# Pair loop of a gated delta-rule layer: turned norms and turned keys in PSUM banks of their own, and another order of VectorE's reads

## The chip, the cores and the metric

One Trainium2 chip, eight cores. Every core runs the same program on its own share of the data and exchanges nothing with the others. The metric is the device time of the slowest core in microseconds (us), the median of several runs.

## What is computed

`reference` has two layers. The first, on `x` of shape (4, 512, 128), is the one that the change touches. It has 16 heads of width 64:

```
h = silu(causal_depthwise_conv4(rmsnorm(x)))
q, k, v = h @ q_w, h @ k_w, h @ v_w          # per head; q and k divided by their norms
alpha = sigmoid(h @ alpha_w + alpha_b)       # a decay per key channel
beta  = sigmoid(h @ beta_w + beta_b)         # one per head and token
for each token t:
    s = s * alpha_t                          # state, 64 x 64 per head
    u = k_t @ s
    s = s + beta_t * outer(k_t, v_t - u)
    y_t = q_t @ s
y = x + (rmsnorm_per_head(y) @ out_w) * gate(x)
y = y + gated feed-forward of rmsnorm(y)
```

The second part is a two-layer transformer with local attention (window 64) and a gated feed-forward on the result. The change doesn't touch it.

## The kernel before, in words

A core takes one of the four sequences and one half of it: 512 tokens, of which the first 128 only warm the state up (`LEAD`). Stage a makes `hT`. Stage b is the recurrence. The end of stage b and stage d are the rest. All matrices are fp32.

Stage b works on head pairs, `HP` = 8 of them, two heads to the 128 partitions. `step(b)`, for b = 0 to 7, does three things at once, woven by hand into one fixed order for each engine:

- the **levels** of pair b: six doubling levels that build the decayed products of keys and queries inside blocks of 64 tokens, and the inverse of the triangular matrix of the delta rule. `level(b, l)` on TensorE writes the PSUM tile `lv` (two banks). VectorE masks that into `em` (`take_level`) and grows `kq` by the next decay products (`grow_kq`). GpSimd grows `kr` and `tot` (`grow_kr`) and adds to `mt` (`add_m`). The inverse is improved by `times_t` (TensorE, into `wk`), `copy_y` (ScalarE), `t_times` (TensorE, into `wk` again), `take_t` (VectorE) and `turn_t` (a transpose on VectorE).
- the **chain** of pair b-1: eight blocks, one after another. For block s: the state is read by `chain_x(s)` into `xo`, VectorE subtracts (`take_x(s)`), `chain_u(s)` multiplies by the inverse into `cu`, ScalarE copies (`copy_u`), `chain_s(s)` gives the state's update, VectorE takes it (`take_s(s)`, which writes `st`), and `chain_o(s)` adds the output. `take_o` reads the outputs.
- the **preparation** of pair b+1: `prep_q`, `prep_k`, `prep_a`, `prep_ssq`, `prep_v` (projections and sums of squares, all into the one bank `pj`). `norms` on VectorE makes the reciprocals, the small tile `bk`, and then spreads beta over norm squared over 128 x 512 in `bk2`. `scale_v` reads the values out of `pj`. `prep_bb` turns `bk2` on TensorE (four 128 x 128 transposes) into `pj`. `scale_alpha` multiplies that by alpha. `start_kq` makes the first `kq` of the next pair, for which `level(b+1, 0)` waits.

At the end of a step, for pair b-1, `turn_y` turns the normalised output into `pj`, ScalarE copies it, `project` multiplies by `out_w` into `pj`, and VectorE adds that to `acc` (`add_out`). Last in the step comes `turn_k(b)`: the keys are turned into `pj`, ScalarE copies them (`copy_k_rows`) to `kh`, which `chain_s` of the next step reads.

PSUM has eight banks: `pj` 1, `lv` 2, `wk` 2, `xo` 2, `cu` 1. So `pj` is shared, in the order of one step, by q, k, alpha, the sums of squares, v, the turned norms (`bb`), the turned y, the projection and the turned keys. Each waits until the one before has been read. In a step the order on TensorE around the change is: `level(b, 0)`, `chain_u(b, 0)`, `prep_q(b+1)`, `chain_s(b, 0)`, `level(b, 1)`, ...; later `chain_x(6)`, `t_times(4)`, `chain_u(6)`, `prep_bb`, `chain_s(6)`, `chain_o(6)`, `times_t(5)`, `chain_x(7)`, `turn_y`, `chain_u(7)`, `t_times(5)`, `chain_o(7)`, `project`, `turn_k(b)`. In step 7 there is nothing more to prepare. `keep_busy` matmuls stand in those places, and the keys of pair 7 are turned in the middle of the step.

Every engine executes its own list in order. A wait stops everything behind it on that engine. Lines used below: L396 `chain_x`, L410 `chain_u`, L422 `chain_s`, L452 `level`, L467 `times_t`, L484 `t_times`, L494 `turn_k`, L500 `prep_q`, L538 `prep_v`, L547 `prep_bb`, L566 `project`; on VectorE L991 and L994 `take_s`, L1005 `take_x`, L1016 `take_level`, L1031 `grow_kq`, L1058 `take_t`, L1046 `turn_t`, L1078 `add_out`, L1092 the spread of the norms, L1099 `scale_v`, L1107 `scale_alpha`, L1113 and L1118 `start_kq`; on GpSimd L1302 `grow_kr`.

## Time and profile before

| | |
|---|---|
| median of 3 runs | 432.71 us (429.97 to 436.74) |
| the profiled execution's own time | 432.48 us |
| span of its slowest core (core 4) | 430.7 us |
| busy share of that span | TensorE 86%, VectorE 65%, ScalarE 39%, GpSimd 36% |
| mean granted TensorE clock, core 4 | 0.965 |

The span runs from the first to the last instruction. The own time is the metric for that same execution, 1.8 us more. A busy share is an average over stages with different limits, so it names no bound by itself. Steps 2 to 6 take 32.2 us each in this trace. Step b is counted from `level(b, 0)`.

### The profile page before, as it was taken

The page shows a single profiled execution, that of the slowest core. Times are in us where ns is not written, and L with a number is a line of the kernel's source. Part 1 is how long each engine was busy: PE and PEld are TensorE (multiplying, and loading weights), DVE is VectorE, ACT ScalarE, POOL GpSimd, SP SyncE. Part 2 cuts the span into 40 slices and gives each one's busy share as a digit, 9 for nine tenths or more (in the row PEclk, how much of TensorE's full clock was granted, in tenths as well). Part 3 has the DMA queues.
Part 4 walks back from the last instruction along what each step waited for, and adds up shares of the span by engine and source line. Part 5 has one row for each costly group of instructions (what it writes and reads, how often), then busy time and mean ns, then how long its engine had stood idle before and what let it go on. Part 6 is the DMA issues. An engine that isn't in the chain of part 4 may idle for free. (4 is left out here: it accounts for less than half of the span.)

```text
span 430.7 us, 15236 instructions; the slowest of 8 cores (424.7 to 430.7 us)
## 1 busy us (share of the span) xinstructions
PE 369.6 (86%) x6586; PEld 279.4 (65%) x6586; DVE 280.3 (65%) x570; ACT 165.9 (39%) x342; POOL 157.0 (36%) x229
## 2 busy tenths in 40 slices
PE   2769889889889889889889889989998698987895
PEld 2346768768758758758758757864664575646754
DVE  4348676786776876876876876644557664495634
ACT  3433434144235235235235211321324563644733
POOL 1418656675365365365365364400102100021020
PEclk9988999899999999999999999978999999998998
DMA  6883000000000000000000000000001010010100
GB/s 156 258 266 117 5 3 3 3 4 3 3 2 6 2 4 3 3 2 5 2 3 4 4 2 3 4 4 0 2 0 25 2 26 2 1 25 2 27 2 18
DMA packets 8726, 10.76 MB, mean 25 GB/s; under 512 B 1194, under 2 KB 6740, under 8 KB 8660
## 3 DMA queue, kind: packets, MB, share of 16 engines
q1 hardware_dynamic: 8660, 9.79, 8.2%
q8 instruction: 52, 0.85, 0.8%
q14 instruction: 14, 0.11, 0.1%
HBM read 8.53 MB, written 0.20 MB: 20 GB/s over the span
## 5 line engine op out<-in xcount | busy, mean ns | idle before, releaser
L467 PE MATMUL b_wk<-b_td,b_em 64*64 64x64 f32 x1280 | 47.6, 223 | 2.9 <-DVE b_em L1016 2.6
L845 ACT ACTIVATE b_ysb<-b_wk 128x512 f32<-128x512 f32 x40 | 23.9, 597 | 67.9 <-PE b_wk L467 67.9
L467 PEld LDWEIGHTS b_wk<-b_td,b_em 64*64 64x64 f32 x1280 | 42.4, 137 | 5.6 <-DVE b_em L1016 4.4
L1288 POOL TENSOR_TENSOR b_mt<-b_mt,b_em 128x192 f32<-128x192 f32 x48 | 39.5, 823 | 14.0 <-DVE b_em L1016 13.9
L1016 DVE TENSOR_TENSOR b_em<-b_lv,w_masks 128x512 f32<-128x512 f32 x48 | 32.7, 681 | 11.0 <-PE b_lv L452 10.5
L452 PE MATMUL b_lv<-b_kq,b_kr 64*64 64x64 f32 x1536 | 36.4, 226 | 4.0 <-issue 1.9
L484 PE MATMUL b_wk<-b_ysb,b_tT 64*64 64x64 f32 x1024 | 38.2, 221 | 0.1
L1302 POOL TENSOR_TENSOR b_kr<-b_kr,b_tot 128x256 f32<-128x256 f32 x40 | 26.9, 672 | 29.8 <-PE b_lv L452 29.8
L2071 POOL TENSOR_TENSOR d_qx<-d_qx,d_qc 128x512 f32<-128x512 f32 x6 | 7.6, 1270 | 78.6 <-DVE d_qx L1925 78.6
L452 PEld LDWEIGHTS b_lv<-b_kq,b_kr 64*64 64x64 f32 x1536 | 29.8, 136 | 9.1 <-DVE b_kq L1031 5.2
L484 PEld LDWEIGHTS b_wk<-b_ysb,b_tT 64*64 64x64 f32 x1024 | 33.8, 134 | 2.1 <-ACT b_ysb L845 1.0
L841 ACT ACTIVATE b_us<-b_cu 64x128 f32<-64x128 f32 x56 | 15.1, 270 | 51.7 <-PE b_cu L410 51.5
L1031 DVE TENSOR_TENSOR b_kq<-b_kq,b_tot 128x512 f32<-128x512 f32 x40 | 31.9, 798 | 0.2
L1058 DVE TENSOR_TENSOR b_td<-b_td,b_wk 128x256 f32<-128x256 f32 x32 | 13.4, 418 | 20.5 <-PE b_wk L484 20.5
L1302 POOL TENSOR_TENSOR b_kr<-b_kr,b_al 128x256 f32<-128x256 f32 x8 | 6.8, 845 | 54.4 <-PE b_lv L452 54.4
L410 PEld LDWEIGHTS b_cu<-b_xsb,b_tT 64*64 64x64 f32 x196 | 15.0, 134 | 15.4 <-DVE b_xsb L1005 15.4
L994 DVE SCALAR_TENSOR_TENSOR b_st<-b_st,b_totc,b_cu 128x64 f32<-128x64 f32 x42 | 11.3, 268 | 20.2 <-PE b_cu L422 20.2
L396 PE MATMUL b_xo<-b_st,b_kq 64*128 64x64 f32 x196 | 21.5, 296 | 3.2 <-DVE b_st L994 3.1
L410 PE MATMUL b_cu<-b_xsb,b_tT 64*64 64x64 f32 x196 | 20.7, 225 | 3.1 <-DVE b_xsb L1005 3.1
L1046 DVE STREAM_TRANSPOSE b_tT<-b_td 128x512 f32<-128x512 f32 x32 | 22.6, 708 | 0.6
L1849 ACT ACTIVATE d_ex<-d_pb,d_low,d_rn 128x128 f32<-128x128 f32 x48 | 17.4, 470 | 10.2 <-DVE d_low L1951 10.2
L422 PE MATMUL b_cu<-b_us,b_kh 64*64 64x64 f32 x196 | 18.7, 237 | 1.6 <-ACT b_us L841 1.6
(299 smaller groups left out, 863.9 us busy)
## 6 DMA issues: line engine op xcount, KB each, us to landing
w_wqkv<-in_wqkv_dram SPq DMA_DIRECT2D x2, 768.0 KB
d_vs<-d_vs SPq DMA_DIRECT2D x8, 130.0 KB, 2.3
w_ff<-in_ff_w_dram SPq DMA_DIRECT2D x3, 256.0 KB, 4.3
w_w<-in_w_dram SPq DMA_DIRECT2D x2, 341.0 KB
w_wv<-in_v_w_dram SPq DMA_DIRECT2D x1, 512.0 KB, 6.1
w_wo<-in_out_w_dram SPq DMA_DIRECT2D x1, 512.0 KB, 10.5
w_awo<-in_wo_dram SPq DMA_DIRECT2D x2, 256.0 KB
w_wqka<-in_k_w_dram SPq DMA_DIRECT2D x1, 448.0 KB, 7.6
```

What stands on the lines that cost most here:

```text
L396: mm = nc.tensor.matmul(xo[:, h, s * Q:(s + 1) * Q], kq[p][rows(h), s * C:(s + 1) * C], st[rows(h), :], start=True, stop=True)
L410: mm = nc.tensor.matmul(cu[r, h * DK:(h + 1) * DK], tT[p % 2][r, h, cols(c)], rhs, start=True, stop=True)
L422: mm = nc.tensor.matmul(cu[rows(h), P:P + DK], kh[p % 2][r, c, rows(h)], us[r, h, :], start=True, stop=True)
L452: mm = nc.tensor.matmul(out, kr2[b % 2][rows(h), c * C + q * Q:c * C + (q + 1) * Q], halves(w, c * 2 * C + 3 * q * Q, n, True, Q, [(1 - 2 ...
L467: mm = nc.tensor.matmul(wk[r, h, cols(c)], em[r, e_slot(l, h), cols(c)], td[b % 2][r, h, cols(c)], start=True, stop=True)
L484: mm = nc.tensor.matmul(wk[r, h, cols(c)], t, y, start=True, stop=True)
L845: nc.scalar.activation(ysb[:, :, :], wk[:, :, 0:TC], ACT.Copy).then_inc(y_copy.sem, 1)
L1016: nc.vector.tensor_tensor(halves(em, e_slot(l, 0) * TC, n, True, TC, [TC, 4]), view(lv, 0, [[256, 4], [n, 128 // n], [1, n]]), view(masks, ...
L1031: nc.vector.tensor_tensor(v, v, first_products(l, n), ALU.mult).then_inc(kq_up.sem, 1)
L1046: nc.vector.transpose(tT[b % 2][:, :, :].rearrange("p h n -> p (h n)"), td[b % 2][:, :, :].rearrange("p h n -> p (h n)")).then_inc(tT_up.s ...
L1288: nc.gpsimd.tensor_tensor(v, v, halves(em, (e_slot(l, 0) + 1) * TC + Q, n, True, TC - Q, [2 * TC, 2]), ALU.add).then_inc(mt_up.sem, 1)
L1302: nc.gpsimd.tensor_tensor(v, v, second_products(l, n), ALU.mult).then_inc(kr_up.sem, 1)
```

## The change

- `turn_k(b)` goes from the end of step b to step b+1, between `level(b+1, 0)` and `chain_u(b+1, 0)`, and for b < 7 into the first bank of `wk` in place of `pj`. It waits for the last `take_t` of pair b (`t_up`) and no longer for `add_out`. `copy_k_rows` reads that bank, and `times_t(b+1, 1)` waits for the copy.
- `prep_bb` writes the second bank of `lv` in place of `pj`. It waits for `take_level(b, 5)` (`lvl_done`) and no longer for `scale_v`.
- `turn_y` waits only for `scale_v`, and `prep_q` for `add_out` of the step before (or `scale_v`), since the keys and norms have left `pj`.
- VectorE's order: `take_x(1)` ahead of `start_t`; `norms` split, with its three small operations where they were, then `take_s(5)`, then the spread (`spread_norms`), then `take_level(5)`; `take_x(6)` ahead of `grow_kq(5)`; `turn_t(4)` and `take_s(6)` ahead of `scale_v` and `scale_alpha`.

No instruction is added or taken away; some are moved, and some write or read another bank.

```
--- before.py
+++ after.py
@@ -318,6 +318,8 @@
 
         q_bank, k_bank, a_bank, v_bank = (
             lambda b, own=own: pj if b else own for own in (wk[:, 0, :], wk[:, 1, :], xo[:, 1, :], lv[:, 0, :]))
+        k_rows_bank = lambda b: wk[:, 0, :] if b < LP else pj
+        bb_bank = lv[:, 1, :]
         beta_bank, gate_bank = cu, xo[:, 0, :]
 
 
@@ -459,6 +461,8 @@
                 pe.wait_ge(lvl_done.sem, lvl_done.at(0, b, l + 1))
                 if l == 1:
                     pe.wait_ge(t_start.sem, t_start.at(0, b))
+                    if b:
+                        pe.wait_ge(kh_copy.sem, kh_copy.at(0, b - 1))
                 else:
                     pe.wait_ge(t_up.sem, t_up.at(0, b, l - 1))
                 for c in range(NC):
@@ -486,17 +490,20 @@
 
             def turn_k(b):
                 pe.wait_ge(kr_up.sem, kr_up.at(0, b))
-                if b > 1:
-                    pe.wait_ge(acc_done.sem, acc_done.at(0, b - 1 if b < LP else b - 2))
+                if b < LP:
+                    pe.wait_ge(t_up.sem, t_up.at(0, b))
                 else:
-                    pe.wait_ge(kab_done.sem, kab_done.at(0, b + 1))
+                    pe.wait_ge(acc_done.sem, acc_done.at(0, b - 2))
                 for c in range(NC):
-                    mm = nc.tensor.transpose(pj[:, tile(c)], kr2[b % 2][:, tile(c)], ident[:, :])
+                    mm = nc.tensor.transpose(k_rows_bank(b)[:, tile(c)], kr2[b % 2][:, tile(c)], ident[:, :])
                 mm.then_inc(kh_mm.sem, 1)
 
 
             def prep_q(b):
-                pe.wait_ge(kh_copy.sem, kh_copy.at(0, max(b - 2, -1)))
+                if b > 3:
+                    pe.wait_ge(acc_done.sem, acc_done.at(0, b - 3))
+                elif b:
+                    pe.wait_ge(bv_done.sem, bv_done.at(0, b - 1))
                 nc.tensor.matmul(q_bank(b)[:, LEAD:], wqka[:, 0, b, :], hT[:, 0, LEAD:], start=True, stop=True).then_inc(q_mm.sem, 1)
 
             def prep_k(b):
@@ -542,16 +549,16 @@
 
                 pe.wait_ge(norm_steps.sem, norm_steps.at(0, b))
                 if b:
-                    pe.wait_ge(bv_done.sem, bv_done.at(0, b))
+                    pe.wait_ge(lvl_done.sem, lvl_done.at(0, b - 1))
                 for c in range(NC):
-                    mm = nc.tensor.transpose(pj[:, tile(c)], bk2[:, c, :], ident[:, :])
+                    mm = nc.tensor.transpose(bb_bank[:, tile(c)], bk2[:, c, :], ident[:, :])
                 mm.then_inc(bb_mm.sem, 1)
 
             def turn_y(b):
 
                 pe.wait_ge(y_norm.sem, y_norm.at(0, b))
                 if b + 2 < HP:
-                    pe.wait_ge(kab_done.sem, kab_done.at(0, b + 2))
+                    pe.wait_ge(bv_done.sem, bv_done.at(0, b + 2))
                 elif b < LP:
                     pe.wait_ge(kh_copy.sem, kh_copy.at(0, LP))
                 elif b == LP:
@@ -575,11 +582,12 @@
 
                 level(b, 0)
                 if b:
+                    turn_k(b - 1)
                     chain_u(b, 0)
                 if more:
                     prep_q(b + 1)
                 else:
-                    pe.wait_ge(kh_copy.sem, kh_copy.at(0, b - 1))
+                    pe.wait_ge(acc_done.sem, acc_done.at(0, LP - 2))
                     keep_busy(pj, T)
                 if b:
                     chain_s(b, 0)
@@ -669,8 +677,6 @@
                     chain_o(b, 7)
                 if b > 1:
                     project(b - 1)
-                if more:
-                    turn_k(b)
 
             def turn_last_keys():
 
@@ -890,7 +896,7 @@
 
             def copy_k_rows(b):
                 act.wait_ge(kh_mm.sem, kh_mm.at(0, b))
-                nc.scalar.activation(kh[b % 2][:, :, :], pj[:, :].rearrange("p (c d) -> p c d", d=P),
+                nc.scalar.activation(kh[b % 2][:, :, :], k_rows_bank(b)[:, :].rearrange("p (c d) -> p c d", d=P),
                                      ACT.Copy).then_inc(kh_copy.sem, 1)
 
             def step(b):
@@ -1087,6 +1093,10 @@
                 dve.wait_ge(norm_steps.sem, norm_steps.at(0, b, 2))
                 heads = slice(b * 2, b * 2 + 2)
                 nc.vector.tensor_tensor(bk[:, :, :], beta[:, 0, :, heads], r[:, 1], ALU.mult).then_inc(norm_steps.sem, 1)
+
+            def spread_norms(b):
+
+                r = rn[b % 3]
                 dve.wait_ge(norm_steps.sem, norm_steps.at(0, b, 3))
                 dve.wait_ge(bb_mm.sem, bb_mm.at(0, b - 1))
                 nc.vector.tensor_tensor(
@@ -1104,7 +1114,7 @@
             def scale_alpha(b):
                 dve.wait_ge(bb_mm.sem, bb_mm.at(0, b))
                 dve.wait_ge(alpha_done.sem, alpha_done.at(0, b))
-                nc.vector.tensor_tensor(ka[:, :], pj[:, :], al[:, :], ALU.mult).then_inc(kab_done.sem, 1)
+                nc.vector.tensor_tensor(ka[:, :], bb_bank[:, :], al[:, :], ALU.mult).then_inc(kab_done.sem, 1)
 
             def start_kq(b):
 
@@ -1125,9 +1135,9 @@
                 if b:
                     take_s(b, 0)
                 start_tT(b)
+                if b:
+                    take_x(b, 1)
                 start_t(b)
-                if b:
-                    take_x(b, 1)
                 take_level(b, 1)
                 grow_kq(b, 1)
                 if b:
@@ -1162,21 +1172,22 @@
                 turn_t(b, 3)
                 if more:
                     norms(b + 1)
+                if b:
+                    take_s(b, 5)
+                if more:
+                    spread_norms(b + 1)
                 take_level(b, 5)
                 if b > 1:
                     invert_y(b - 1)
                 if b:
-                    take_s(b, 5)
+                    take_x(b, 6)
                 grow_kq(b, 5)
-                if b:
-                    take_x(b, 6)
                 take_t(b, 4)
+                turn_t(b, 4)
+                if b:
+                    take_s(b, 6)
                 if more:
                     scale_v(b + 1)
-                turn_t(b, 4)
-                if b:
-                    take_s(b, 6)
-                if more:
                     scale_alpha(b + 1)
                 if b:
                     take_x(b, 7)
@@ -1197,7 +1208,7 @@
             dve.wait_ge(beta_sig, 1)
             nc.vector.tensor_tensor(beta[:, 0, :, :], bs[:, :, :], view(columns, spans["live"].start, [[1, NC], [0, H]]), ALU.mult).then_inc(beta_done, 1)
             dve.wait_ge(beta_done, 1)
-            for prepare in (norms, scale_v, scale_alpha, start_kq):
+            for prepare in (norms, spread_norms, scale_v, scale_alpha, start_kq):
                 prepare(0)
             dve.wait_ge(wts["m_in"], 16 * wts["m_loads"])
             for b in range(HP):

```

## Rows read from the trace of the kernel before

**Rows 1.** All cores: span and mean granted TensorE clock.

```profile
core 0: 426.5 us, clock 0.977
...
core 4: 430.7 us, clock 0.965
```

**Rows 2.** Table of stretches, core 4: stretch, length, busy time by engine, PEclk.

```profile
83.00:86.40 3.40, 3.25 (x46) 2.83 (x46) 1.50 (x4) 0.00 (x0) 3.40 (x11) 0.51 0.00 0
185.80:218.00 32.20, 28.45 (x692) 23.21 (x691) 24.06 (x50) 11.88 (x25) 16.34 (x22) 1.00 0.01 3
```

**Rows 3.** TensorE's waits over steps 3 to 6 (121.4 to 250.2): total, times, longest.

```profile
PE b_pj L547 <- DVE b_bv L1099: 4.0, 4, 1.0
PE b_pj L494 <- DVE acc L1078: 3.8, 4, 1.0
```

**Rows 4.** Timeline of TensorE, step 5 into 6: start, length, instruction, idle before.

```profile
206.95 0.22 PE L422 MATMUL b_cu<-b_us,b_kh 64*64 64x64 f32 x1
...
208.84 0.33 PE L396 MATMUL b_xo<-b_st,b_kq 64*128 64x64 f32 x2 [0.53 <-DVE b_st L994]
...
215.59 0.91 PE L566 MATMUL b_pj<-b_yT,w_wo 128*128 128x384 f32 x2
...
217.47 0.63 PE L494 MATMUL b_pj<-ident,b_kr 128*128 128x128 f32 x4 [0.96 <-DVE acc L1078]
...
219.71 0.33 PE L422 MATMUL b_cu<-b_us,b_kh 64*64 64x64 f32 x4
```

**Rows 5.** Timeline of VectorE, the second half of step 5.

```profile
207.12 0.69 DVE L1092 TENSOR_TENSOR b_bk<-b_bk,b_rn 128x512 f32<-128x512 f32 x1
207.84 0.69 DVE L1016 TENSOR_TENSOR b_em<-b_lv,w_masks 128x512 f32<-128x512 f32 x1
...
208.55 0.24 DVE L994 SCALAR_TENSOR_TENSOR b_st<-b_st,b_totc,b_cu 128x64 f32<-128x64 f32 x1
208.70 1.05 DVE L1031 TENSOR_TENSOR b_kq<-b_kq,b_tot 128x512 f32<-128x512 f32 x1
209.67 0.27 DVE L1005 TENSOR_TENSOR b_xsb<-b_bv,b_xo 64x128 f32<-64x128 f32 x1
210.41 0.42 DVE L1058 TENSOR_TENSOR b_td<-b_td,b_wk 128x256 f32<-128x256 f32 x1 [0.46 <-PE b_wk L484]
210.75 0.68 DVE L1099 TENSOR_TENSOR b_bv<-b_pj,b_bk 128x512 f32<-128x512 f32 x1
211.35 0.70 DVE L1046 STREAM_TRANSPOSE b_tT<-b_td 128x512 f32<-128x512 f32 x1
212.51 0.28 DVE L994 SCALAR_TENSOR_TENSOR b_st<-b_st,b_totc,b_cu 128x64 f32<-128x64 f32 x1 [0.47 <-PE b_cu L422]
212.71 0.68 DVE L1107 TENSOR_TENSOR b_ka<-b_pj,b_al 128x512 f32<-128x512 f32 x1
213.88 0.29 DVE L1005 TENSOR_TENSOR b_xsb<-b_bv,b_xo 64x128 f32<-64x128 f32 x1 [0.48 <-PE b_xo L396]
...
214.67 0.68 DVE L1118 TENSOR_TENSOR b_kq<-b_ka,b_kr 128x512 f32<-128x512 f32 x1
...
215.98 0.42 DVE L1058 TENSOR_TENSOR b_tT<-b_tT,b_wk 128x256 f32<-128x256 f32 x1
...
216.79 0.53 DVE L1078 TENSOR_TENSOR acc<-acc,b_pj 128x384 f32<-128x384 f32 x1
```

**Rows 6.** Timeline of VectorE at the heads of steps 1, 2 and 6.

```profile
59.75 0.21 DVE L991 COPY b_st<-b_cu 128x64 f32<-128x64 f32 x1
...
91.29 0.21 DVE L991 COPY b_st<-b_cu 128x64 f32<-128x64 f32 x1
...
218.79 0.69 DVE L1016 TENSOR_TENSOR b_em<-b_lv,w_masks 128x512 f32<-128x512 f32 x1 [1.47 <-PE b_lv L452]
...
220.15 0.21 DVE L991 COPY b_st<-b_cu 128x64 f32<-128x64 f32 x1
```

**Rows 7.** Timeline of GpSimd, head of step 6.

```profile
222.95 0.74 POOL L1302 TENSOR_TENSOR b_kr<-b_kr,b_tot 128x256 f32<-128x256 f32 x1
```

More of the change, by code:

```diff
@@ L577, in step @@
                 if b:
+                    turn_k(b - 1)
                     chain_u(b, 0)
@@ L671, in step @@
                     project(b - 1)
-                if more:
-                    turn_k(b)
             def turn_last_keys():
@@ L1164, in step @@
                     norms(b + 1)
+                if b:
+                    take_s(b, 5)
+                if more:
+                    spread_norms(b + 1)
                 take_level(b, 5)
@@ L1168, in step @@
                 if b:
-                    take_s(b, 5)
+                    take_x(b, 6)
                 grow_kq(b, 5)
-                if b:
-                    take_x(b, 6)
                 take_t(b, 4)
-                if more:
-                    scale_v(b + 1)
                 turn_t(b, 4)
@@ L1179, in step @@
                 if more:
+                    scale_v(b + 1)
                     scale_alpha(b + 1)
@@ L1199, in _ @@
             dve.wait_ge(beta_done, 1)
-            for prepare in (norms, scale_v, scale_alpha, start_kq):
+            for prepare in (norms, spread_norms, scale_v, scale_alpha, start_kq):
                 prepare(0)
```

33 lines of the change are left out of this document (21 added, 12 removed).

## The prediction, made before the changed kernel was run

> **What bounds the kernel now.** I read the cores first. The slowest, core 4, has a span of 430.7 us, 4.2 us more than core 0, at a lower clock [rows 1]. All cores run the same program, so those 4.2 us are no property of the pair loop. Where one piece of them comes from can be seen: in 3.4 us of step 1 core 4 was granted 0.51 of the clock, which is the 1.2 GHz level, while the steady step 5 has 1.00, or 2.4 GHz [rows 2].
>
> Then the table of stretches. In step 5 (32.2 us) TensorE is busy 28.45 us and VectorE 24.06 us [rows 2]. Neither is full, though TensorE's share counts matmul ends that overlap. So the question is who waits for whom. TensorE's list of waits over four steps is led by two: the turned norms (L547) wait for `scale_v`, 4.0 us in 4 times, and the turned keys (L494) wait for `add_out`, 3.8 us in 4 times [rows 3]. Both are waits for the one bank `pj`, not for data. They matter because of what is queued behind them: behind L547 stand `chain_s(6)` and `times_t(5)`; behind L494 stands `level(b+1, 0)`, the first work of the next step, while VectorE idles 1.47 us for it [rows 6].
>
> Last the timeline of VectorE. State number 5 (L994) is taken at 208.55, though the last of `chain_s(5)` began at 206.95 and takes 0.22: it stood behind the spread of the norms and the mask of level 5. TensorE then idled 0.53 us for that state [rows 4, 5].
>
> **The change, step by step.** I lay step 5 out again with the new order. Durations are those of the rows, counted from the start of one instruction to the start of the next on VectorE where they follow without a gap.
>
> *Middle of the step, VectorE.* The small norms end by 207.12. `chain_s(5)` is done at 206.95 + 0.22 = 207.17 [rows 4], so `take_s(5)` starts at 207.22 and takes 0.20 (L994 to L1107, 212.51 to 212.71). The spread, 0.70 (0.69 long), starts at 207.42. `take_level(5)`, 0.61, starts at 208.12. `invert_y`, 0.10, ends at 208.83. On TensorE `chain_x(6)` can start where `prep_v` left off, 208.84 - 0.53 = 208.31 [rows 4]; with 0.44 for its four matmuls it is read at 208.83 by `take_x(6)` without a stall. `grow_kq(5)`, 0.97, runs from 209.13 to 210.10. `take_t(4)`, 0.34, then starts at 210.10 against 210.41 before, so the state taken early has given only 0.3 us here: the grown `kq` now lies between. `turn_t(4)`, 0.64, starts at 210.44, `take_s(6)`, 0.20, at 211.08, `scale_v`, 0.60, at 211.28, `scale_alpha`, 0.62, at 211.88, and `take_x(7)` at 212.50 against 213.88 [rows 5]. That is **1.38 us earlier**. Most of it is the two gaps of 0.47 and 0.48 us that VectorE had for TensorE, and TensorE was late there by its 0.99 us for `pj`.
>
> *Can TensorE keep up?* From 208.31 it has `chain_x(6)` 0.37, `t_times(4)` 0.98, `chain_u(6)` 0.38, the turned norms 0.56, `chain_s(6)` 0.18, `times_t(5)` 1.08, `chain_x(7)` 0.37, `turn_y` 0.5: together 4.4, to 212.7 (issue times, estimated from the same rows of the trace that Rows 4 are drawn from). VectorE delivers block 7 at 212.8. The two are level, so there is no reserve on TensorE. I take 1.38.
>
> *End of the step.* `chain_u(7)`, `t_times(5)` and `project` follow `take_x(7)` as before, all 1.38 earlier. `project` starts at 215.59 - 1.38 = 214.21 [rows 4] and gives TensorE free after 0.84. Now `level(b+1, 0)` is next. It needs `start_kq`, which ended at 214.67 + 0.68 = 215.35 and now at 213.97 [rows 5]. So it starts at 215.05. Before, it started behind the turned keys at 217.47 + 0.56 = 218.03 [rows 4]. That is 1.38, plus the wait of 0.96, plus 0.56 of the keys: 2.9 us earlier. VectorE's `add_out` (216.79 before) ends at 215.95 and `take_level(0)` starts then, 2.84 before 218.79 [rows 5, 6]. VectorE has almost no gap left.
>
> *Head of the next step.* The keys haven't gone. They now stand behind `level(0)`, and their 0.63 us (4 transposes) push `chain_u(0)`, `prep_q` and `chain_s(0)` back. `chain_s(0)` came 219.71 - 218.03 = 1.68 after the level; now 2.31. `take_s(0)` comes at 215.05 + 2.31 + 0.40 = 217.76 against 220.15 [rows 4, 6]. **A full step is 2.4 us shorter.** The new wait for `t_up` has `chain_u(0)` and `prep_q` queued behind it; `take_t(5)` ends at 215.98 - 1.38 + 0.42 = 215.02 [rows 5], before the level has even run, so it costs nothing. Without that cover each tenth lost goes straight to the chain. `copy_k_rows` (the same 0.6 us as before) ends before `chain_s(0)` needs it; ScalarE's `copy_u(0)` behind it is hidden by `prep_q`.
>
> *First half of a step.* Order and waits are unchanged, except `take_x(1)` ahead of a 0.7 us transpose. `times_t(1)` waits for the mask of level 1, which comes when it did. Nothing. GpSimd starts with the level, 0.6 before the rest of the head in relative terms, so its `grow_kr(1)` (ended 222.95 + 0.74 = 223.69 [rows 7]) is no later for TensorE than now.
>
> *The sum.* Steps 2 to 6 have a projection at the end: 5 x 2.4 = 12.0. Steps 0 and 1 have none, so `turn_k` didn't wait for a sum. They have the middle, and at the boundary the 0.63 of the keys only changes sides: 1.3 each, 2.6. In step 7 `take_s(5)` now stands ahead of the mask but its product comes late (no norms fill the time), and `take_x(6)` stands ahead of `grow_kq(5)`: 0.2 lost. Together 14.4. From the profiled execution's 432.48 that gives 418.1. It lies 0.2 under the median of 432.71, so the median goes to 418.3. I write 418.
>
> *What the trace doesn't show.* (a) The transposes into the bank of `wk` or `lv` beside the readers of the other bank: the nearest rows are the same four transposes in `pj`, 0.63 [rows 4], and nothing here excludes a gain; I take 0.63, with 0 to 1.2 as ends (all hidden, or the copy on ScalarE of 0.6 in line as well). That is plus or minus 0.6 in 5 to 7 steps, 3 to 4 us. (b) `grow_kq(5)` beside GpSimd: 1.05 [rows 5] beside it, and for the same tile elsewhere the step has about 0.7; if it falls clear, 0.3 per step more is gained, 2 us; if its neighbours are hit as well, 2 us less. (c) Core 4's lost clock of step 1: 3.4 us at half speed [rows 2] is worth up to 1.7 us, which the changed kernel may or may not have. So the bounds are 418 - 5 = 413 and 418 + 5 = 423.
>
> **The rivals.** *Half of it.* VectorE's list between `take_s(5)` and `take_level(0)` has no gap left in my layout, 207.22 to 215.95. Were some of its operations slower side by side with ScalarE's and GpSimd's new neighbours, or TensorE 0.7 us late at block 7 (I gave it no reserve), the middle gives nothing and the boundary 1.0: 5 x 1.0 + a little, 6 us, time 426.5. For it: the balance above. Against it: the same operations in their present company are what I used.
>
> *Slower by its own head.* The keys and their copy move in front of `chain_u(0)`. If `level(b+1, 0)` was in truth not held by the keys but by `start_kq` or the projection, it gains nothing, and each of seven steps pays the 0.63: 437. It decides once the level starts less than 0.6 us earlier. Against it: `start_kq` ended at 215.35, 2.7 us ahead of the level, and the projection about 1 us ahead of the keys [rows 4, 5].
>
> *The clock.* In this trace the clock fell to 0.51 in step 1 just after TensorE had idled for the turned norms, and held 3.4 us [rows 2]. Such a dip costs at most 3.4 / 2 = 1.7 us. One dip in each of the seven steps gives back 12 of the 14.4, time 430; it takes nine to end slower, and two per step give 442. Against it: the steady steps with two waits of about 1 us stay at 1.00 [rows 2, 3], and the new order has fewer and shorter waits. The Trainium skill ("TensorE: Matmul & The Clock Gate", section "A second HAM failure mode: psum-queue depth-cycling") tells of a kernel that cycled through PSUM banks and lost its clock again and again by short idle stretches of TensorE; this change does use more banks in turn, and by that rule the time would go to this rival. In step 5 here, with eight banks in turn, the clock is 1.00 [rows 2], so I give it little.
>
> **Chances.** The forecast (413 to 424) 0.80; half of it (424 to 429) 0.11; the clock (426 to 442) 0.05; its own head 0.04. A measurement of this kernel tells about 2% from no change, here 424.1 and 441.4. Faster by over 2%: 0.81. Within 2%: 0.16. Slower: 0.03. The range takes in the bounds and half of the first rival: 413 to 426.
>
> **What would show it.** In the profile after: the step from `level(0)` to `level(0)` 29.8 us in place of 32.2; no wait for VectorE ahead of L547 and of the turned keys; level 0 right behind `project`; `take_s(5)` ahead of the spread; VectorE without a gap of over 0.3 us from `take_s(5)` to `grow_kq(0)` of the next step, and then a gap of some 0.4 us ahead of `take_s(0)`. Wrong would be: a wait of TensorE for VectorE ahead of `level(0)`; a new wait of `chain_u(7)` well over 0.3 us; PEclk below 1.00 in the steady steps; or DVE rows longer than the same ones before.

## The result, and the profile after

| | before | after |
|---|---|---|
| median of 4 runs | 434.02 us (429.97 to 436.74) | 412.79 us (412.39 to 415.23) |
| ratio to before | | 0.9555, 95% interval 0.9513 to 0.9598 |
| profiled execution: own time | 432.48 us | 412.78 us |
| its slowest core's span | 430.7 us (core 4) | 411.0 us (core 1) |

The kernel is 4.4% faster. The profiled execution lost 19.7 us, where 14.4 had been forecast. The median of 412.8 lies just under the range that began at 413.

The answer to [rows 1], spans and mean granted clock of two cores:

```profile
core 0: 408.2 us, clock 0.972
...
core 1: 411.0 us, clock 0.971
```

Core 0 went from 426.5 to 408.2 us, 18.3 less. The rest of the 19.7 is the slowest core's excess over it, 4.2 before and 2.8 now. Where that excess comes from is told below.

The steady step, to be read beside [rows 2] (stretch, length, busy times of TensorE, its weight loads, VectorE, ScalarE and GpSimd, then PEclk), on core 1:

```profile
174.00:203.00 29.00, 28.13 (x694) 23.11 (x694) 23.12 (x50) 11.75 (x25) 16.24 (x23) 1.00 0.01 3
```

This is nearly the same work in 29.0 us where it took 32.2: TensorE was busy 28.45 of 32.20 and is busy 28.13 of 29.00, at a clock of 1.00 both times.

TensorE's waits over four steps (116 to 235 us), beside [rows 3]:

```profile
PE b_wk L471 <- DVE b_em L1022: 1.8, 4, 0.5
...
PE b_cu L424 <- ACT b_us L847: 1.0, 4, 0.3
```

Both waits for the bank `pj` are gone. What is left is up to 0.5 us per step for the mask of level 1, and up to 0.3 for a copy. Line numbers have moved: L454 is `level`, L471 `times_t`, L488 `t_times`, L498 `turn_k`, L554 `prep_bb`, L573 `project`; on VectorE L997 and L1000 `take_s`, L1011 `take_x`, L1022 `take_level`, L1037 `grow_kq`, L1042 the start of the inverse (L1036 before), L1102 the spread, L1084 `add_out`; on GpSimd L1313 `grow_kr`, L1327 the product of neighbouring decays (L1316 before), L1332 `square_y`.

TensorE at the end of a step, beside [rows 4] (start, length, instruction):

```profile
199.70 0.91 PE L573 MATMUL b_pj<-b_yT,w_wo 128*128 128x384 f32 x2
...
200.55 0.35 PE L454 MATMUL b_lv<-b_kq,b_kr 64*64 64x64 f32 x8
...
201.18 0.66 PE L498 MATMUL b_wk<-ident,b_kr 128*128 128x128 f32 x4
```

The level starts 0.85 us after the projection did, and the turned keys come behind it.

VectorE, second half of step 5 and head of step 6, beside [rows 5, 6]:

```profile
192.81 0.28 DVE L1000 SCALAR_TENSOR_TENSOR b_st<-b_st,b_totc,b_cu 128x64 f32<-128x64 f32 x1
...
193.01 0.68 DVE L1102 TENSOR_TENSOR b_bk<-b_bk,b_rn 128x512 f32<-128x512 f32 x1
...
193.61 0.68 DVE L1022 TENSOR_TENSOR b_em<-b_lv,w_masks 128x512 f32<-128x512 f32 x1
...
194.54 0.98 DVE L1037 TENSOR_TENSOR b_kq<-b_kq,b_tot 128x512 f32<-128x512 f32 x1
...
196.52 0.25 DVE L1000 SCALAR_TENSOR_TENSOR b_st<-b_st,b_totc,b_cu 128x64 f32<-128x64 f32 x1
...
198.00 0.29 DVE L1011 TENSOR_TENSOR b_xsb<-b_bv,b_xo 64x128 f32<-64x128 f32 x1
...
200.91 0.54 DVE L1084 TENSOR_TENSOR acc<-acc,b_pj 128x384 f32<-128x384 f32 x1
...
201.37 0.68 DVE L1022 TENSOR_TENSOR b_em<-b_lv,w_masks 128x512 f32<-128x512 f32 x1
...
203.36 0.22 DVE L997 COPY b_st<-b_cu 128x64 f32<-128x64 f32 x1 [0.61 <-PE b_cu L424]
...
203.50 0.69 DVE L1042 TENSOR_TENSOR b_tT<-b_ident,b_em 128x512 f32<-128x512 f32 x1
```

From `take_s(5)` at 192.81 to the growth behind the mask of level 0, which starts at 201.97, the profile shows no wait of VectorE. Then it idles 0.61 us ahead of the first state, 203.36.

The distance from one step's first state (`take_s(0)`) to the next one's, for steps 1 to 6, read from VectorE's timeline (L991, after: L997):

```
core 0 before   30.36  32.14  32.20  32.20  32.20  32.34   sum 191.44
core 0 after    28.81  29.79  29.11  29.10  29.10  29.32   sum 175.23
core 4 before   31.54  32.20  32.19  32.29  32.18  32.33   sum 192.73
core 1 after    28.79  29.79  29.10  29.10  29.10  29.31   sum 175.19
```

So the loop gives 16.2 us on core 0 and 17.5 between the two slowest cores. Up to the first of these states 2.3 us went (59.75 to 57.48), of which 1.5 lie before the inverse of pair 0 is even started (34.50 to 33.01). Over all cores and all runs of this document that start lies between 32.6 and 35.7 us, on the eight cores of the kernel before alone between 32.6 and 34.8, so I count it as chance. Step 0 itself gave 0.8. Step 7 gave nothing: 28.75 before and 28.77 after from its first state to the first operation that follows its chain (252.48 to 281.23, and 232.67 to 261.44). The whole rest of the span behind step 7's first state is as long as before, 178.2 and 178.3. 1.5 + 0.8 + 17.5 - 0.1 = 19.7.

### The profile page after: what moved, and what is told of

It is laid out like the page before. It is cut to its first block and busy times, and to the rows that moved or that the text cites. A ratio compares the mean times of both kernels' runs of the same rounds, so it can differ in the third digit from the quotient of the medians.

```text
span 411.0 us, 15236 instructions; the slowest of 8 cores (407.8 to 411.0 us)
## 1 busy us (share of the span) xinstructions
PE 366.1 (89%) x6586; PEld 278.3 (68%) x6586; DVE 275.6 (67%) x570; ACT 164.9 (40%) x342; POOL 158.1 (38%) x229
## 5 line engine op out<-in xcount | busy, mean ns | idle before, releaser
L471 PE MATMUL b_wk<-b_td,b_em 64*64 64x64 f32 x1280 | 46.7, 220 | 4.1 <-DVE b_em L1022 3.7
L471 PEld LDWEIGHTS b_wk<-b_td,b_em 64*64 64x64 f32 x1280 | 41.6, 135 | 7.1 <-DVE b_em L1022 5.9
L454 PE MATMUL b_lv<-b_kq,b_kr 64*64 64x64 f32 x1536 | 37.2, 227 | 3.4 <-issue 2.4
L1313 POOL TENSOR_TENSOR b_kr<-b_kr,b_tot 128x256 f32<-128x256 f32 x40 | 26.8, 671 | 30.4 <-PE b_lv L454 30.4
L488 PE MATMUL b_wk<-b_ysb,b_tT 64*64 64x64 f32 x1024 | 38.2, 221 | 0.0
L454 PEld LDWEIGHTS b_lv<-b_kq,b_kr 64*64 64x64 f32 x1536 | 30.4, 136 | 9.3 <-issue 5.6
L488 PEld LDWEIGHTS b_wk<-b_ysb,b_tT 64*64 64x64 f32 x1024 | 33.8, 134 | 1.8 <-ACT b_ysb L851 0.8
L1022 DVE TENSOR_TENSOR b_em<-b_lv,w_masks 128x512 f32<-128x512 f32 x48 | 32.5, 677 | 3.1 <-PE b_lv L454 2.8
L1037 DVE TENSOR_TENSOR b_kq<-b_kq,b_tot 128x512 f32<-128x512 f32 x40 | 32.0, 800 | 0.2
L1064 DVE TENSOR_TENSOR b_td<-b_td,b_wk 128x256 f32<-128x256 f32 x32 | 13.3, 416 | 16.7 <-PE b_wk L488 16.7
L1000 DVE SCALAR_TENSOR_TENSOR b_st<-b_st,b_totc,b_cu 128x64 f32<-128x64 f32 x42 | 11.3, 270 | 18.1 <-PE b_cu L424 17.4
L1313 POOL TENSOR_TENSOR b_kr<-b_kr,b_al 128x256 f32<-128x256 f32 x8 | 6.7, 841 | 33.0 <-PE b_lv L454 33.0
## 6 DMA issues: line engine op xcount, KB each, us to landing
w_wo<-in_out_w_dram SPq DMA_DIRECT2D x1, 512.0 KB, 10.5
```

Source lines behind the costliest of these rows:

```text
L454: mm = nc.tensor.matmul(out, kr2[b % 2][rows(h), c * C + q * Q:c * C + (q + 1) * Q], halves(w, c * 2 * C + 3 * q * Q, n, True, Q, [(1 - 2 ...
L471: mm = nc.tensor.matmul(wk[r, h, cols(c)], em[r, e_slot(l, h), cols(c)], td[b % 2][r, h, cols(c)], start=True, stop=True)
L488: mm = nc.tensor.matmul(wk[r, h, cols(c)], t, y, start=True, stop=True)
L1022: nc.vector.tensor_tensor(halves(em, e_slot(l, 0) * TC, n, True, TC, [TC, 4]), view(lv, 0, [[256, 4], [n, 128 // n], [1, n]]), view(masks, ...
L1037: nc.vector.tensor_tensor(v, v, first_products(l, n), ALU.mult).then_inc(kq_up.sem, 1)
L1313: nc.gpsimd.tensor_tensor(v, v, second_products(l, n), ALU.mult).then_inc(kr_up.sem, 1)
```

## The operation that became shorter

A steady step lost 3.10 us and not 2.4. The 0.7 of difference are in one instruction that the change doesn't touch, the start of the inverse on VectorE, a `tensor_tensor` of 128 x 512 with both inputs in SBUF. Before, head of step 6, VectorE and then GpSimd:

```profile
220.28 1.39 DVE L1036 TENSOR_TENSOR b_tT<-b_ident,b_em 128x512 f32<-128x512 f32 x1
```

```profile
219.63 1.49 POOL L1316 TENSOR_TENSOR b_tot<-b_al 128x512 f32<-128x512 f32 x1
```

After, the same place. VectorE's row stands above, 203.50, 0.69 us long. GpSimd's:

```profile
202.16 1.48 POOL L1327 TENSOR_TENSOR b_tot<-b_al 128x512 f32<-128x512 f32 x1
...
203.61 1.27 POOL L1332 TENSOR_TENSOR b_ysq<-b_yt 128x384 f32<-128x384 f32 x1
```

Before, it started at 220.28, in the middle of GpSimd's product (until 219.63 + 1.49 = 221.12), and took 1.39. After, the head of the step had slid by 0.69 against the level, because of the turned keys (first state 2.81 us behind the level, 2.12 before). The product was nearly over (203.64), and it took 0.69. GpSimd's squaring took 1.27 us both times (it began at 221.09 before and at 203.61 after, each time while the start of the inverse ran on). The rows give a rule of thumb: the length is the time until the GpSimd instruction under way ends, plus 0.55. Here 221.12 - 220.28 + 0.55 = 1.39. The same sum gives the length of all 64 starts of the inverse in the trace before, eight steps on eight cores, to 0.01 us: 1.52 with 0.97 left (step 0), 1.32 with 0.77 (step 2), 1.24 with 0.69 (step 7). With 0.13 us left or less the operation takes the 0.68 that it takes alone.

The Trainium skill ("SBUF — State Buffer", section "🔬 SBUF: two separate sides") has a rule for this: VectorE, in an operation with two SBUF inputs, and GpSimd, in one that reads SBUF, share a port pair as an exclusive lock, and the one that starts first has it for its whole instruction. The trace agrees that it is a stop and not half speed: however long the overlap, 0.15 or 0.97 us, 0.55 are left to do when GpSimd ends, so at most 0.13 of the 0.68 are done by then.

Not every VectorE operation is held. The mask of level 1, which reads one input from PSUM, took its usual length though a GpSimd addition was under way until 205.52:

```profile
205.29 0.69 DVE L1022 TENSOR_TENSOR b_em<-b_lv,w_masks 128x512 f32<-128x512 f32 x1
```

```profile
204.84 0.68 POOL L1299 TENSOR_TENSOR b_mt<-b_mt,b_em 128x192 f32<-128x192 f32 x1
```

## Where the clock went that core 4 had lost

In the trace before, the granted clock fell to 0.50 for 3.4 us once between the first states of steps 1 and 7 on seven of the eight cores (not on core 0). That step was longer by 1.2 to 1.5 us: 33.68 and 33.65 us on cores 7 and 5, 33.58 on core 6, 33.78, 33.74 and 33.76 on cores 1, 2 and 3 (all against 32.2, or 32.34 for step 6), 31.54 against 30.36 on core 4. After, it fell on no core in these steps, and all eight agree within 0.03 us in every one. Core 7 in its long step before, and in the same step after (same columns as above):

```profile
121.50:153.70 32.20, 28.68 (x676) 23.87 (x667) 22.58 (x48) 11.01 (x24) 14.86 (x22) 0.95 0.02 4
```

```profile
116.00:145.00 29.00, 28.12 (x695) 23.11 (x694) 23.03 (x51) 11.78 (x25) 16.35 (x22) 1.00 0.02 4
```

0.95 of the clock before and 1.00 after. Each of the seven falls began within 0.3 us of the end of TensorE's idle time for the turned norms. On core 5 it began at 147.2:

```profile
147.03 0.91 PE L547 MATMUL b_pj<-ident,b_bk 128*128 128x128 f32 x4 [0.99 <-DVE b_bv L1099]
```

The two kernels below that keep both waits and both banks of the kernel before, with GpSimd's product cut short, show nine more such falls, on five cores and on four, all in the same place. But the wait alone doesn't bring it: the keys alone and VectorE's order alone keep the same 0.99 us of idle time in each step, and in their traces the clock fell in none of these steps on any core. (With the keys alone, step 1 of cores 3 and 4 is 0.7 us longer, at a clock of 1.00.) Nor does a bank of its own for the norms protect from it: two kernels built on the change, below, lost the clock in step 2, behind another wait. Each trace is one execution, and what decides between a fall and none stays open.

Most of the slowest core's excess is another fall, behind the loop, and it didn't go. Core 4 before, core 1 after (same columns):

```profile
284.40:294.60 10.20, 9.43 (x101) 6.45 (x100) 3.66 (x12) 2.37 (x7) 0.83 (x1) 0.50 0.01 2
```

```profile
264.30:274.50 10.20, 9.37 (x108) 6.65 (x109) 3.45 (x12) 2.59 (x9) 0.83 (x1) 0.50 0.01 2
```

From step 7's first state to the end of the span these two cores took 178.2 and 178.3 us, the core 0 of either kernel 174.9, and core 6 before, with a clock of 1.00 there until 424 us, 171.7. The change reorders a little of step 7 and nothing behind it; the length of this stretch differs from core to core of one execution, and it weighs on every median below.

## The experiments

Steady step means the distance between first states in steps 3 to 5. It tells the parts apart better than the medians, which also hold the clock that the slowest core lost outside the loop. "Loop gain" is 191.44, the sum over steps 1 to 6 on core 0 before, less the same sum on one core that lost no clock in them (core 5; for the kernels built on the changed one, core 0).

| kernel | median us | ratio to before (95%) | steady step us | loop gain us |
|---|---|---|---|---|
| before | 434.02 | | 32.20 | |
| keys only | 425.88 | 0.9835 (0.9768 to 0.9901) | 30.60 | 7.4 |
| norms only | 422.56 | 0.9756 (0.9683 to 0.9829) | 31.17 | 6.1 |
| VectorE's order only | 427.89 | 0.9876 (0.9814 to 0.9937) | 31.60 | 3.5 |
| both banks, old order | 416.77 | 0.9654 (0.9605 to 0.9702) | 29.57 | 13.2 |
| the change, again | 413.12 | 0.9550 (0.9512 to 0.9588) | 29.10 | 16.2 |

**The changed kernel, run once more** beside others, with nothing edited:

> The changed kernel once more, as the base of the three beside it: ratio to the kernel before 0.955, within 0.005.

It gave 0.9550 where the first comparison had 0.9555.

**Turned keys only.**

```diff
+        k_rows_bank = lambda b: wk[:, 0, :] if b < LP else pj
                 level(b, 0)
                 if b:
+                    turn_k(b - 1)
                     chain_u(b, 0)
...
                 if b > 1:
                     project(b - 1)
-                if more:
-                    turn_k(b)
```

with the copy's bank and the waits of the change for this bank; `prep_q` waits for `scale_alpha` or `add_out`.

> Only the turned keys move (second step's head, bank of wk); the norms stay in the shared bank and VectorE keeps its old order. Theory A (the head slides 0.6 us behind GpSimd's product over 128x512, and the start of the inverse on VectorE then runs in 0.7 us instead of 1.39): a full step gains 0.9 at its boundary plus 0.7, and steps 0 and 1 the 0.7 alone, 9 to 10 us in all, and the start of the inverse shows 0.70 us in the trace. Rival B (the extra time of the full change comes from the middle of the step, where the norms and VectorE's order are): 0.9 in each of five steps, 4.6 us, and 1.39 us stays.

The steady step lost 1.60 us: 0.91 at the boundary and 0.69 in the start of the inverse, which shows 0.68 to 0.70 us in steps 2 to 6. That is A and not B. In all the loop gave 7.4 and not 9 to 10: step 1 was not shorter (30.80 against 30.36), and there the start of the inverse still took 1.19. Step 1 ends with TensorE idling 0.4 us ahead of the turned keys of step 2, for `take_t(5)`; that is the size of the 0.4 by which it grew, but that it is the cause isn't shown.

**Turned norms only.**

```diff
+        bb_bank = lv[:, 1, :]
...
             def prep_bb(b):
...
-                    pe.wait_ge(bv_done.sem, bv_done.at(0, b))
+                    pe.wait_ge(lvl_done.sem, lvl_done.at(0, b - 1))
...
-                    mm = nc.tensor.transpose(pj[:, tile(c)], bk2[:, c, :], ident[:, :])
+                    mm = nc.tensor.transpose(bb_bank[:, tile(c)], bk2[:, c, :], ident[:, :])
```

`scale_alpha` reads that bank, and `turn_y` waits for `scale_v` in place of `scale_alpha`.

> Only the turned norms move to the second bank of lv; keys and VectorE's order as before. By the layout of the trace before, take_x(7) comes 0.9 us earlier in every step that prepares a pair: 6 to 6.5 us in all. Theory A: the start of the inverse keeps its 1.39 us. Rival B: more than 8 us.

The steady step lost 1.03 us, the loop 6.1, and the start of the inverse kept 1.39, as expected. The median fell by 10.5, which would be rival B's number (more than 8), but the rest is not in the steps that B meant. In the profiled executions the slowest core's span fell by 10.8 us, from core 4's to core 2's: 7.3 in the loop (of which 1.3 is core 4's lost clock) and 6.6 behind it (178.2 to 171.6; the clock was 1.00 from 248 to 419 us), less 2.7 in step 0, where this core lost clock, and 0.4 at the start.

**VectorE's order only**, with the values still ahead of the fourth turn.

```diff
                 start_tT(b)
-                start_t(b)
                 if b:
                     take_x(b, 1)
+                start_t(b)
...
                 if more:
                     norms(b + 1)
+                if b:
+                    take_s(b, 5)
+                if more:
+                    spread_norms(b + 1)
                 take_level(b, 5)
                 if b > 1:
                     invert_y(b - 1)
                 if b:
-                    take_s(b, 5)
-                grow_kq(b, 5)
-                if b:
                     take_x(b, 6)
+                grow_kq(b, 5)
```

> Only VectorE's order: state 5 ahead of the spread of the norms, read 6 ahead of growth 5, read 1 ahead of the first transpose. The values stay ahead of the fourth turn, since behind the shared bank they must. Banks as before. Both theories: the values are read 0.3 to 0.5 us earlier in six steps, 2 to 3 us in all; the start of the inverse keeps 1.39 us.

0.60 per steady step and 3.5 in the loop, a little over the 2 to 3 that were expected. 1.39 stayed. By its time alone (a ratio of 0.9876) this kernel and the one before lie within 2%; the steps tell them apart, on every core.

**Both banks, VectorE's old order**: the two edits together.

> Both new banks and the new place of the turned keys, VectorE's old order. If the parts simply add, the norms' bank gives 0.9 to 1.0 and the keys 1.6 to 1.7 in a full step, 2.6 together: 16 us in all, and the order alone is worth the 3 us that are left to the full change. Rival: the two banks overlap in what they gain, and the order carries more: 12 us or less.

2.63 per steady step is 1.60 + 1.03, so the two banks add to the hundredth. The median fell by 16.2, the expected 16, but only 13.2 of it is in the loop. What is missing there is in step 1, which gave 0.95 and not 2.6 (29.41 against 30.36), and in step 2, which gave 1.8 (30.34 against 32.14); there the start of the inverse took 1.17 and 1.46 us. The order is then worth the last 0.47 of a step, 3.0 us in the loop.

**GpSimd's product cut short, in the kernel before.**

```diff
+                if l == 0:
+                    out, one, two = tot[:, 0:8], al[:, 0:8], al[:, 8:16]
                 nc.gpsimd.tensor_tensor(out, one, two, ALU.mult).then_inc(tot_up.sem, 1)
```

> The kernel before, but GpSimd's product of neighbouring decays at level 0 is 8 columns wide and not 512, so the decay products of the later levels are wrong and GpSimd is free 1.4 us earlier. Theory A: the start of the inverse on VectorE takes 0.7 us instead of 1.39, 0.7 in each of 7 or 8 steps, about 5 us in all. Rival: if its 1.39 us has another cause (PSUM, ScalarE, TensorE beside it), it stays and the time is the same within 1 us.

432.64 us, ratio 0.9986 (0.9944 to 1.0028), steady step 32.14. A's forecast of the length and of the time failed, and by the time alone it would be the rival's case. The rows say otherwise, VectorE and GpSimd of step 6 on core 5:

```profile
219.40 1.34 DVE L1036 TENSOR_TENSOR b_tT<-b_ident,b_em 128x512 f32<-128x512 f32 x1
```

```profile
219.37 0.82 POOL L1323 TENSOR_TENSOR b_ysq<-b_yt 128x384 f32<-128x384 f32 x1
```

With the product gone, the squaring of the output had moved up. It began 0.03 us before the start of the inverse and ran until 220.19: 0.79 + 0.55 = 1.34. One obstacle had taken the other's place. In step 0, which has no squaring, the start took 0.68 instead of 1.52.

**The same, with GpSimd quiet** until the inverse is started.

```diff
+                    if l == 0:
+                        pool.wait_ge(tT_start.sem, tT_start.at(0, b))
                     if l == 0 and b > 1:
                         square_y(b - 1)
```

> As the short product (level 0's product of neighbouring decays 8 columns wide, so later decays are wrong), and in addition GpSimd waits for the start of the inverse to be finished before it squares the output. With the short product alone the squaring had begun 0.03 us before the start of the inverse, which still took 1.34 us. Theory A (an operation of VectorE with two SBUF inputs that starts while a GpSimd instruction is under way runs at about half speed): now 0.70 us in steps 1 to 7, 0.6 to 0.7 earlier in each, about 4.5 us faster than before in all. Rival (its length has another cause): it stays at 1.3 and the time is that of the kernel before.

429.29 us, ratio 0.9938 (0.9906 to 0.9970): less than 1% faster, 3.7 us where 4.5 had been expected. The steady step is 31.48, 0.66 less than with the short product alone. Same core, same step:

```profile
214.78 0.67 DVE L1036 TENSOR_TENSOR b_tT<-b_ident,b_em 128x512 f32<-128x512 f32 x1
```

```profile
215.54 0.83 POOL L1323 TENSOR_TENSOR b_ysq<-b_yt 128x384 f32<-128x384 f32 x1 [0.75 <-DVE b_tT L1036]
```

0.67 to 0.69 us in every step and on every core. The two kernels differ only in that GpSimd waits, so the cause is shown: it is the GpSimd instruction under way. The "half speed" of this expectation is not what the rows give. 1.34 and 1.39 look like twice 0.68, but at half speed the 0.46 us of overlap in the next kernel would give 0.91 (0.46, and the 0.45 that are then left), and it shows 1.01.

**q's projection behind the state**, in the changed kernel, so that the first state is sooner.

```diff
                     chain_u(b, 0)
+                    chain_s(b, 0)
                 if more:
                     prep_q(b + 1)
...
-                if b:
-                    chain_s(b, 0)
```

> The changed kernel, with the projection of q behind the state update at the head of a step and not ahead of it, so that the first state is ready 0.3 to 0.4 us earlier. Theory A: the start of the inverse then begins while GpSimd's product is under way and takes 1.2 to 1.39 us in place of 0.70, so each step is 0.2 to 0.5 us longer, 1 to 3 us slower than the changed kernel. Rival: it stays at 0.70 and the step is 0.3 us shorter, 2 us faster.

417.61 us, ratio 0.9665 (0.9608 to 0.9722), slower than the changed kernel by some 1%; steady step 29.77, 0.67 longer. VectorE and GpSimd, step 5:

```profile
176.81 1.01 DVE L1041 TENSOR_TENSOR b_tT<-b_ident,b_em 128x512 f32<-128x512 f32 x1
...
178.51 0.29 DVE L1010 TENSOR_TENSOR b_xsb<-b_bv,b_xo 64x128 f32<-64x128 f32 x1 [0.69 <-PE b_xo L398]
```

```profile
175.78 1.49 POOL L1326 TENSOR_TENSOR b_tot<-b_al 128x512 f32<-128x512 f32 x1
```

The product ends at 177.27; 177.27 - 176.81 + 0.55 = 1.01, and this is the length. The first state came 0.30 us sooner behind the level, and the start of the inverse took 0.31 more, so VectorE was through with it as late as before. The 0.67 come from elsewhere: in the second row `take_x(1)` idled 0.69 for `chain_x(1)`. TensorE was late with that because `chain_s(0)`, now ahead of q's projection, has to wait for ScalarE's copy:

```profile
176.29 0.33 PE L424 MATMUL b_cu<-b_us,b_kh 64*64 64x64 f32 x4 [0.47 <-ACT b_us L846]
```

In the changed kernel q's projection stood in front of it and filled that time; here it, level 1 and `chain_x(1)` come behind the wait. So A had the length right in kind (1.01 where it said 1.2 to 1.39), and the step is longer for a reason that A hadn't named. The prediction had named it, in a half sentence: `copy_u(0)` is "hidden by `prep_q`".

**Growth of level 5 with GpSimd held back**, in the changed kernel.

```diff
+                    if l == 0 and b == LP:
+                        pool.wait_ge(tT_start.sem, tT_start.at(0, b))
                     if l == 0 and b > 1:
                         square_y(b - 1)
+                    if l == LEVELS - 1:
+                        pool.wait_ge(kq_up.sem, kq_up.at(0, b))
                     add_m(b, l)
```

> The changed kernel, with GpSimd waiting at level 5 until VectorE has grown the keys and queries, and in step 7 until the inverse is started. Theory A: the growth of level 5 takes 0.68 us in place of 0.97 and the start of the inverse in step 7 0.7 in place of 1.27; each step is 0.3 us shorter as long as the normalised output is still in time for its turning: 2 to 2.5 us faster than the changed kernel, about 410.5. Rival: GpSimd's two operations, 0.8 us later, become the wait of the turned output, and the time is the same or longer.

412.67 us, ratio 0.9562 (0.9514 to 0.9610): not to be told from the changed kernel by its time. Step 5, VectorE, on core 0:

```profile
197.55 0.68 DVE L1037 TENSOR_TENSOR b_kq<-b_kq,b_tot 128x512 f32<-128x512 f32 x1
...
198.42 0.42 DVE L1064 TENSOR_TENSOR b_td<-b_td,b_wk 128x256 f32<-128x256 f32 x1 [0.20 <-PE b_wk L488]
```

The growth took 0.68 in place of 0.98, but then VectorE idled 0.20 for TensorE's products, and the step stayed 29.10. TensorE's queue sets this stretch, not VectorE's, as my layout had half said ("no reserve"). The other side of the edit is a loss. GpSimd also scales the tables for the rotary embedding of the second part, ahead of its own step 2. They came later still, GpSimd's first growth of step 2 ended at 88.70, and TensorE idled for it ahead of `level(2, 1)`:

```profile
87.37 1.33 POOL L1313 TENSOR_TENSOR b_kr<-b_kr,b_al 128x256 f32<-128x256 f32 x1
```

```profile
88.80 0.59 PE L454 MATMUL b_lv<-b_kq,b_kr 64*64 64x64 f32 x25 [1.66 <-issue]
```

Step 2 took 30.97 us on core 4, where the clock stayed at 1.00, in place of 29.79. On the seven other cores the clock fell to 0.50 too, between 0.6 us before the end of this idle time and 1.4 us behind it, for 3.4 us on core 0 (31.88 us) and for 6.8 on the rest (33.1). So the loop was 3.1 us longer on the slowest core, core 7, and the same total hides it: behind step 7's first state that core took 172.7 us where the changed kernel's slowest took 178.3, with no fall of the clock right behind the loop. The changed kernel has the wait in step 2 too, if smaller:

```profile
86.70 0.30 PE L454 MATMUL b_lv<-b_kq,b_kr 64*64 64x64 f32 x5 [0.48 <-issue]
```

**The head reordered**, on top of the change. This came out of the finding: let VectorE start the inverse at once, and keep GpSimd's product off it.

```diff
                 grow_kq(b, 0)
+                start_tT(b)
                 if b:
                     take_s(b, 0)
-                start_tT(b)
+                start_t(b)
                 if b:
                     take_x(b, 1)
-                start_t(b)
...
+                if l == 0:
+                    pool.wait_ge(tT_start.sem, tT_start.at(0, b))
```

`add_m(0)`, `add_m(1)` and `square_y` go behind GpSimd's growth of levels 1 and 2, and `sum_y` ahead of `take_t(2)`.

> The changed kernel with another head: VectorE starts the inverse before it takes the first state, and transposes before it takes the first read; GpSimd waits for the start of the inverse before its product over 128x512, then grows first and does its additions and the squaring later; the sum of the squares goes to a gap of VectorE. Theory A (the port, not the place, made the start of the inverse long): it takes 0.70 us although it stands where GpSimd's product was, the mask of level 1 comes 0.8 us earlier and TensorE's wait of 0.46 us for it is gone: 0.3 to 0.46 in each of seven steps, 2 to 3 us faster than the changed kernel. Rival: the state, taken later or not, or GpSimd's later product holds level 2 back, and nothing or a loss of 1 us comes out.

410.71 us, ratio 0.9495 (0.9453 to 0.9538), against 0.9550 (0.9512 to 0.9588) of the changed kernel beside it. The intervals overlap; the steps don't. The start of the inverse took 0.68 us in all steps, and the steady step went from 29.10 to 28.3, 0.8 less, twice what was expected. Step 2 took 30.3 to 32.5 us: the tables again, worse (the 32.5 is core 0, where the clock fell behind a wait of 1.09 us).

**The same, and the tables in two halves**, ahead of step 2 and of step 3. `scale_tables` is the body of the loop over the two layers, which before stood ahead of step 2.

```diff
-            for lw in wts["layers"]:
+            def scale_tables(lw):
...
             for b in range(2, HP):
+                scale_tables(wts["layers"][b - 2]) if b < 4 else None
                 step(b)
```

> As the reordered head, and GpSimd scales the rotary tables of one layer ahead of step 2 and of the other ahead of step 3, not both ahead of step 2. In the changed kernel step 2 is 29.8 us against 29.1 because level 1 waits for GpSimd there. Expected: 0.7 us less in step 2 and nothing elsewhere, 3 to 4 us faster than the changed kernel in all. Rival: the second half of the tables costs step 3 what step 2 gains.

**407.47 us, ratio 0.9420 (0.9386 to 0.9454)**: faster than the kernel before by 5.8% and than the change by 5.65 us beside it (413.12), where 3 to 4 had been expected. The steps on core 3: 27.75, 28.52, 28.24, 28.27, 28.28, 28.49. Its head of step 5, VectorE and GpSimd:

```profile
170.70 0.68 DVE L1042 TENSOR_TENSOR b_tT<-b_ident,b_em 128x512 f32<-128x512 f32 x1
...
171.38 0.22 DVE L997 COPY b_st<-b_cu 128x64 f32<-128x64 f32 x1
...
172.58 0.69 DVE L1022 TENSOR_TENSOR b_em<-b_lv,w_masks 128x512 f32<-128x512 f32 x1
```

```profile
171.46 1.04 POOL L1329 TENSOR_TENSOR b_tot<-b_al 128x512 f32<-128x512 f32 x1 [1.23 <-DVE b_tT L1042]
```

The start of the inverse takes 0.68 in all eight steps, and the mask of level 1 starts 2.58 us after the growth (170.00), where the changed kernel needed 176.19 - 172.87 = 3.32. TensorE's wait for that mask has left its list of waits.

**The tables in two halves, and step 7's start of the inverse**, without the new head.

```diff
+                    if l == 0 and b == LP:
+                        pool.wait_ge(tT_start.sem, tT_start.at(0, b))
                     if l == 0 and b > 1:
                         square_y(b - 1)
...
             for b in range(2, HP):
+                scale_tables(wts["layers"][b - 2]) if b < 4 else None
                 step(b)
```

> The changed kernel, with the tables split as above and GpSimd waiting in step 7 alone for the start of the inverse. Theory A: 0.7 us in step 2, 0.6 in step 7 (0.70 us for the start of the inverse in place of 1.27): 1.3 us faster than the changed kernel, and the steps between unchanged at 29.1 us.

412.91 us, ratio 0.9526 (0.9481 to 0.9570). The time can't be told from the changed kernel's. The steps can: step 2 took 29.09 against 29.82, step 3 29.22 against 29.09, and the start of the inverse in step 7 0.68 against 1.26. The sum of steps 1 to 6 is 1.0 us less on each of the eight cores, 174.2 against 175.2. Little of it shows in the profiled time because the slowest core, core 4 with 411.2 us, started the inverse of pair 0 at 35.0 us, 2.0 later than core 1 of the changed kernel; on both the clock was at 0.50 for 10.2 us behind the loop.

## Why the prediction was right, and where it was not

*What bounds the kernel.* Right. The two waits for `pj` are gone, each bank alone gave about its wait (1.03 and 0.91 us a step for waits of 0.99 and 0.96), and the two added.

*Middle of the step, 1.38.* Right, to a tenth. From `take_s(5)` to `take_x(7)` I had laid out 212.50 - 207.22 = 5.28 us; it is 198.00 - 192.81 = 5.19. That TensorE has no reserve there was right too: with the growth 0.3 us shorter the step didn't change.

*End of the step.* Right. Projection 1.70 after `take_x(7)` (1.71 laid out), level 0.85 after it (0.84).

*Head, 0.6 later.* Right in kind: first state 2.81 behind the level, 2.71 laid out. The transposes of the keys cost what they did in `pj`, 0.66 against 0.63. The new wait of the keys for `take_t(5)`, which was to cost nothing, cost nothing in the full steps; at the head of step 2, with no projection in front, TensorE idled 0.44 us for it.

*First half of a step: "Nothing."* **This is the step that failed.** I took the order and the waits as all that there was, and kept the length of the start of the inverse, 1.39, though the paragraph before had moved it by 0.6 us against GpSimd. Its length was the neighbour's, and it fell to 0.70 in each steady step. Point (b), `grow_kq` beside GpSimd, named only the growth of level 5, and that one was worth nothing. Steps 1 to 6 gave 16.2 us on core 0 against the forecast 13.3. The difference of 2.9 is 0.7 in each of steps 3 to 5, 0.6 in step 6 and 0.25 in step 1. I put all of it down to this operation; in steps 3 to 6 the rows show that, in step 1 it is a remainder.

*Steps 0 and 1, 1.3 each.* Step 1 gave 1.55, with the 0.7 of the shorter operation in it, and step 0 gave 0.8. *Step 2* gave 2.35: its 0.7 went to the rotary tables on GpSimd, whose place in the queue I had left out; with the tables in two halves it took 29.09 us in place of 29.82. *Step 7* cost nothing where I had 0.2.

*Core 4's lost clock.* I had left it out of the sum, as up to 1.7 us. It went, and gave 1.3 between the slowest cores. The start gave 1.5 more, and that is luck. The larger loss of clock, behind the loop, I hadn't read; it is 10.2 us at 0.50 both before and after, and that it cancels is luck as well.

*The rivals.* Half of it, its own head, and the clock all stayed away. The clock went the other way: in the changed kernel it fell in none of steps 1 to 6. That it falls just behind an idle stretch of TensorE was read rightly; nine falls in two other kernels came in the same place. What the Trainium skill ("TensorE: Matmul & The Clock Gate", section "A second HAM failure mode: psum-queue depth-cycling") tells of a kernel that cycled through PSUM banks didn't come to pass in the changed one: PEclk is 1.00 in step 5 with one more kind of data in `wk` and in `lv`.

The forecast sum was 14.4; with 2.9 for the shorter operation, 1.3 for the clock, 1.5 for the start, and -0.4 for steps 0 and 7 and the rest, it is the 19.7 of the profiled execution. Of the 5.3 us by which it exceeds the forecast, 1.5 are chance, and 1.3 are a clock that fell in one trace and not in the other for a reason that stays open.

## What to carry to other kernels

When a shared buffer is split, price what is queued behind each wait for it, on every engine in turn; here that layout by hand was good to a tenth of a microsecond in each stretch. But an operation that slides in time gets new neighbours: check for each one what GpSimd has under way where it starts, and count its length anew. If such an obstacle is taken away, look which instruction moves up into its place before you conclude that it wasn't the cause. And compare steps, not totals: here the clock lost outside the loop moved a core's total by up to 6.6 us.

## What the runs showed of the hardware that I had not expected

- A VectorE operation with two SBUF inputs that starts while a GpSimd instruction is under way ends 0.55 us after that instruction does: 1.39 us (0.84 left of it), 1.34 (0.79), 1.01 (0.46), 0.98 for the growth of level 5 (0.43), against 0.67 to 0.70 alone. A GpSimd instruction that starts later, even 0.11 us later, doesn't lengthen it.
- The other side pays then: the squaring on GpSimd took 1.27 us when it began while such an operation of VectorE was running, 0.83 and 0.82 when not.
- TensorE's granted clock fell to 0.50 for 3.4 us or more behind idle stretches of 1 us: seven times in the trace before and nine times in two like it, always within 0.3 us of the end of the 0.99 us for the turned norms; and in step 2 of another kernel, about an idle stretch of 1.66 us, on seven of eight cores. One such fall cost its step 1.2 to 1.5 us. Two kernels kept the 0.99 us and lost nothing, so the idle stretch isn't the whole cause; the rest was not tested.
